# Second expert matrix applied per 128 tokens in three rounded passes, with the gates multiplied onto its output

## The diff under test

The down product of the second FFN swaps its operands: for each group of 128 tokens, the activations are the stationary matrix and `w2` streams with 128 columns, in three passes for each of an expert's two blocks, 24 passes per expert. The result has tokens on partitions, so that a VectorE instruction multiplies the gate onto it (one number per partition) and adds it to `x_tok`. The gate broadcasts, the gate multiplication on the activations, the transposes back and the copy to `yT` are gone. Gelu is computed twice from PSUM (rounded and full). VectorE and GpSimd share the low parts, one block of each expert each. The routing picks with `match_replace`. In the first layer the leaky step is ScalarE's Prelu, read from PSUM; one-hots and the causal operands have 128 rows (zeros below) instead of 16 and 32. The preparation of `w2`'s parts moves to the attention stage.

```diff
-        b_h = ([b_s0, b_s1] * 2 + [b_s0, b_h1, b_s1] * 4,
-               [b_s0, b_h1, b_s1, b_h0] * 4)
-        b_we = [[b_t, b_h0], [b_w, b_t]]
-        b_fin = [b_s0, b_s1, b_h1, b_h0]
+        b_h = ([b_s0, b_s1] * E, [b_h0, b_h1, b_s0, b_s1] * (E // 2))
+        b_e = [b_o, b_t]
+        b_fin = [b_t, b_y, b_w, b_h0]
...
-        ident_r = sb("ident_r", [SEQ, GB, SEQ], F32R)
-        causal_r = sb("causal_r", [SEQ, SEQ], F32R)
-        selp_r = sb("selp_r", [2 * E, ROUTED, P], F32R)
+        ident_r = sb("ident_r", [P, GB, SEQ], F32R)
+        causal_r = sb("causal_r", [P, SEQ], F32R)
+        selp_r = sb("selp_r", [P, ROUTED, P], F32R)
...
 GpSimd:
             for r in range(RT - 1):
                 soft_sum(1, r)
+                weight_low(1, r + 1)
...
 ScalarE:
-                nc.scalar.copy(gate_s[:, k % 2], b_h0[:]).then_inc(act_g, 1)
+                nc.scalar.activation(leaky[:, k % 2], b_h0[:], ACT.Prelu, alpha=LEAK).then_inc(act_g, 1)
...
-                nc.scalar.activation(gel[k % SLOTS], b_h[c][i][:], ACT.Gelu).then_inc(act_gel, 1)
-
-            def ffn_high(c, i):
-                k = FB * c + i
-                act.wait_ge(dve_pm, k + 1)
-                if k >= LAG:
-                    act.wait_ge(pe_y, k - LAG + 1)
-                nc.scalar.copy(p_h[:, k % LAG], pm[:, k % SLOTS]).then_inc(act_ph, 1)
+                if k >= RING:
+                    act.wait_ge(pe_y, (k - RING) // 2 + 1)
+                nc.scalar.activation(p_h[:, k % RING], b_h[c][i][:], ACT.Gelu).then_inc(act_ph, 1)
+                nc.scalar.activation(p[:, k % RING], b_h[c][i][:], ACT.Gelu).then_inc(act_gel, 1)
...
 VectorE:
-                link(dve.scalar_tensor_tensor(leaky[:, k % 2], g, LEAK, g, ALU.mult, ALU.max))
...
+            def accumulate(c, e):
+                k = E * c + e
+                dve.wait_ge(pe_y, k + 1)
+                ...
+                for g in range(GROUPS):
+                    ins = dve.scalar_tensor_tensor(x_tok[:, c, g], b_e[e % 2][:, g * D:(g + 1) * D],
+                                                   gates[:, c, g, e:e + 1], x_tok[:, c, g], ALU.mult, ALU.add)
+                ins.then_inc(dve_acc, 1)
...
 TensorE:
-                pe.matmul(banks[e % len(banks)][:], sel_r[:, e], gT[:, GT_SLOT[HALVES + c]], start=True,
-                          stop=True).then_inc(pe_wb, 1)
...
-                three(b_ov[c][:], w2_h[:, i], w2_l[:, i], p_h[:, k % LAG], p_l[:, k % LAG], i == 0, i == FB - 1,
-                      low_done(k)).then_inc(pe_y, 1)
...
+            def down_part(dst, first, c, e, g, u):
+                i = 2 * e + u
+                ph, pl = (v[:, (FB * c + i) % RING, g * P:(g + 1) * P] for v in (p_h, p_l))
+                pe.matmul(dst, ph, w2_h[:, i], start=first, stop=False, skip_group_check=True)
+                pe.matmul(dst, ph, w2_l[:, i], start=False, stop=False, skip_group_check=True)
+                return pe.matmul(dst, pl, w2_h[:, i], start=False, stop=(u == 1), skip_group_check=True)
+
+            def ffn_down(c, e):
+                down_ready(c, e)
+                for u in range(2):
+                    for g in range(GROUPS):
+                        ins = down_part(b_e[e % 2][:, g * D:(g + 1) * D], g == 0 and u == 0, c, e, g, u)
+                ins.then_inc(pe_y, 1)
...
+            ffn_down(0, 0)
+            for e in range(2, E):
+                ffn_up(0, 2 * e)
+                ffn_up(0, 2 * e + 1)
+                ...
+                ffn_down(0, e - 1)
+            ffn_up(1, 0)
+            ffn_up(1, 1)
+            ffn_down(0, E - 1)
+            for e in range(1, E):
+                ffn_up(1, 2 * e)
+                ffn_up(1, 2 * e + 1)
+                ffn_down(1, e - 1)
+            ffn_down_last()
```

More of the change, by code:

```diff
@@ L42 @@
 FB = E * F // P
-LAG = 5
-SLOTS = 4
-LOW_TURN = 3
+RING = 4
+LOW_TURN = 2
+K = 2
+ABSENT = 3e38
+CONSTS = 6
 HEADS = 16
@@ L113, in build @@
         w1_h, w1_l = sb("w1_h", [P, FB, P], F32R), sb("w1_l", [P, FB, P], F32R)
-        w2_h, w2_l = sb("w2_h", [P, FB, D], F32R), sb("w2_l", [P, FB, D], F32R)
         ident = sb("ident", [P, P])
-        ident_r = sb("ident_r", [SEQ, GB, SEQ], F32R)
-        causal = sb("causal", [SEQ, SEQ])
-        causal_r = sb("causal_r", [SEQ, SEQ], F32R)
+        ident_r = sb("ident_r", [P, GB, SEQ], F32R)
+        causal = sb("causal", [P, SEQ])
+        causal_r = sb("causal_r", [P, SEQ], F32R)
         head16 = sb("head16", [P, RT, HG])
@@ L154, in build @@
         x1_tok = sb("x1_tok", [P, HALVES, GROUPS, D])
[L155 to L159, removed]
+        p = sb("p", [P, RING, N])
+        p_h, p_l = sb("p_h", [P, RING, N], F32R), sb("p_l", [P, RING, N], F32R)
+        w2_h, w2_l = sb("w2_h", [P, FB, D], F32R), sb("w2_l", [P, FB, D], F32R)
+        gates = sb("gates", [P, HALVES, GROUPS, E])
         stat6 = sb("stat6", [P, GROUPS, 6])
@@ L177, in build @@
                              "ld_w1", "ld_w2"))
-        pool_const, pool_chain, pool_yb, pool_vx, pool_xo, pool_lo, pool_w1, pool_w2 = (
-            sem(s) for s in ("pool_const", "pool_chain", "pool_yb", "pool_vx", "pool_xo",
-                             "pool_lo", "pool_w1", "pool_w2"))
+        pool_const, pool_chain, pool_yb, pool_vx, pool_xo, pool_w1, pool_w2, pool_lo = (
+            sem(s) for s in ("pool_const", "pool_chain", "pool_yb", "pool_vx", "pool_xo", "pool_w1",
+                             "pool_w2", "pool_lo"))
         act_cols, act_x, act_proj, act_g, act_gT, act_y, act_hT, act_qk, act_exp, act_pT = (
@@ L183, in build @@
                              "act_qk", "act_exp", "act_pT"))
-        act_aT, act_re, act_gel, act_yT, act_w1, act_w2, act_wh = (
-            sem(s) for s in ("act_aT", "act_re", "act_gel", "act_yT", "act_w1", "act_w2", "act_wh"))
+        act_aT, act_re, act_gel, act_w1, act_wh = (
+            sem(s) for s in ("act_aT", "act_re", "act_gel", "act_w1", "act_wh"))
         dve_chain, dve_const, act_xh, dve_x, dve_w, dve_gu, dve_split, dve_ld, dve_hn = (
@@ L188, in build @@
                              "dve_ld", "dve_hn"))
-        dve_hl, dve_kx, dve_dif, dve_att, dve_x1, dve_pm, dve_lo, dve_out, dve_qk = (
-            sem(s) for s in ("dve_hl", "dve_kx", "dve_dif", "dve_att", "dve_x1", "dve_pm", "dve_lo",
-                             "dve_out", "dve_qk"))
+        dve_hl, dve_kx, dve_dif, dve_att, dve_x1, dve_acc, dve_gates, dve_out, dve_qk, dve_zero = (
+            sem(s) for s in ("dve_hl", "dve_kx", "dve_dif", "dve_att", "dve_x1", "dve_acc", "dve_gates",
+                             "dve_out", "dve_qk", "dve_zero"))
         pe_x, pe_cols, pe_proj, pe_g, pe_u, pe_wb, pe_down, pe_log, pe_gT, pe_hT = (
@@ L194, in build @@
                              "pe_gT", "pe_hT"))
[L195 to L198, removed]
+        pe_q, pe_k, pe_v, pe_s, pe_pT, pe_pv, pe_aT, pe_o, pe_h, pe_y, pe_last = (
+            sem(s) for s in ("pe_q", "pe_k", "pe_v", "pe_s", "pe_pT", "pe_pv", "pe_aT", "pe_o",
+                             "pe_h", "pe_y", "pe_last"))
+        act_k, act_hh, act_ph, act_w2, dve_lo = (sem(s) for s in ("act_k", "act_hh", "act_ph", "act_w2", "dve_lo"))
         act_v, act_lg, act_hn, pool_sum, dve_sum, dve_mid, dve_rs, pe_lg = (
@@ L201, in build @@
         st_out = sem("st_out")
[L203 to L212, removed]
         ORDER = [SHARED, 0, 1, 2, 3]
@@ L348, in weight_low, with ffn_low @@
                 pool.tensor_tensor(low[:, b], full[:, b], high[:, b].bitcast(F32), ALU.subtract).then_inc(dst, 1)
-            for which in range(2):
-                for n in range(FB // 4):
-                    weight_low(which, n)
+            def ffn_low(c, i):
+                k = FB * c + i
+                pool.wait_ge(act_gel, k + 1)
+                pool.wait_ge(act_ph, k + 1)
+                if k >= RING:
+                    pool.wait_ge(pe_y, (k - RING) // 2 + 1)
+                pool.tensor_tensor(p_l[:, k % RING], p[:, k % RING], p_h[:, k % RING].bitcast(F32),
+                                   ALU.subtract).then_inc(pool_lo, 1)
+            for n in range(FB // 4):
+                weight_low(0, n)
             for r in range(RT):
@@ L362, in _ @@
             spread_values(1, 3)
+            weight_low(1, 0)
             for r in range(RT - 1):
                 soft_sum(1, r)
+                weight_low(1, r + 1)
             residual_bias(1)
             residual_in(0)
-            for i in range(FB):
+            for i in range(0, FB, LOW_TURN):
                 ffn_low(0, i)
             residual_in(1)
-            for i in range(FB):
+            for i in range(0, FB, LOW_TURN):
                 ffn_low(1, i)
@@ L408, in route_T @@
                 act.wait_ge(pe_gT, j + 1)
-                nc.scalar.copy(gT[:, GT_SLOT[j]], b_rt[j][0:2 * E, :]).then_inc(act_gT, 1)
+                if j == 0:
+                    act.wait_ge(dve_zero, 1)
+                nc.scalar.copy(gT[0:2 * E, j], b_rt[j][0:2 * E, :]).then_inc(act_gT, 1)
             def y_copy(c):
```

(232 more changed lines are left out.)

124 lines of the change are left out of this document (40 added, 84 removed).

## The computation

```python
# first expert layer
gp = _leaky(jnp.einsum('th,ehm->etm', x, w_gate))
up = jnp.einsum('th,ehm->etm', x, w_up)
y_all = jnp.einsum('etm,emh->eth', gp * up, w_down)
# second expert layer
logits = hn2 @ router_w.T
rp = jax.nn.softmax(logits, axis=-1)
topw, topi = jax.lax.top_k(rp, K)
gates = jnp.sum(jax.nn.one_hot(topi, E, dtype=hn2.dtype) * topw[..., None], axis=1)
hmid = jax.nn.gelu(jnp.einsum('th,ehf->tef', hn2, w1), approximate=False)
y = jnp.einsum('tef,efh->th', hmid * gates[:, :, None], w2)
return x1 + y.reshape(s, b, h)
```

## Where the time went without the edit

| what | value |
|---|---|
| median of 3 runs | 165.57 us (158.62 to 167.45) |
| profiled execution: span | 156.3 us |
| profiled execution: a time of its own | none recorded beside the span |
| TensorE busy | 138.3 us (89%), 1328 matmuls |
| VectorE busy | 108.3 us (69%), 301 instructions |
| ScalarE busy | 86.1 us (55%), 158 instructions |
| GpSimd busy | 75.2 us (48%), 91 instructions |
| the chain that ended last | PE 63%, DVE 14%, ACT 6% |

### Profiler output for the unedited kernel

The page is one execution under the profiler, slowest core; times in us unless marked ns, Lnnn a source line. Parts: engine busy times, 40 slices in busy tenths (PEclk is TensorE's granted clock), DMA queues, the critical chain, the costliest instruction groups (busy, mean ns, idle before and its releaser), DMA issues.

```text
span 156.3 us, 3524 instructions
## 1 busy us (share of the span) xinstructions
PE 138.3 (89%) x1328; PEld 98.8 (63%) x1328; DVE 108.3 (69%) x301; ACT 86.1 (55%) x158; POOL 75.2 (48%) x91
## 2 busy tenths in 40 slices
PE   0978999997799998999999599999995999999940
PEld 0647777674577866777666366777773677667820
DVE  0597679998689796436898646994979687656520
ACT  3733666336911436743375655499791797677410
POOL 7700099900094843169609163666937056444300
PEclk9999999999999999999999957999999999999997
DMA  3667910000000000000000000000000002000002
GB/s 102 138 179 225 325 49 0 0 0 0 4 6 0 0 4 0 4 6 6 0 4 0 4 0 0 0 0 0 2 0 0 4 0 53 17 0 0 0 5 62
DMA packets 7678, 4.69 MB, mean 30 GB/s; under 512 B 2519, under 2 KB 7150, under 8 KB 7662
## 3 DMA queue, kind: packets, MB, share of 16 engines
q1 hardware_dynamic: 7110, 4.22, 9.7%
q10 hardware_dynamic: 552, 0.26, 0.6%
HBM read 3.95 MB, written 0.52 MB: 29 GB/s over the span
## 4 chain that ended last, share of the span: by engine, by line
PE 63%; DVE 14%; SPq 6%; ACT 6%; issue 5%; DMA 2%; DVEq 0%; ACTq 0%
PE b_y L1007 5%; PE b_h L946 5%; PE b_h L950 4%; PE b_h L947 4%; PE b_y L946 3%; PE b_s L946 3%; PE b_s L1079 3%; PE b_y L956 2%; DMA bo<-in_L_ffn_out_proj_b 2%; PE b_s L947 2%; PE b_s L950 2%; PE b_y L950 2%; PE b_y L947 2%; PE b_w L992 2%; PE b_o L946 2%
## 5 line engine op out<-in xcount | busy, mean ns | idle before, releaser
L341 POOL TENSOR_TENSOR p_l<-w_s,p_h 128x512 fp32r<-128x512 f32 x23 | 29.8, 1309 | 28.2 <-ACT p_h L487 28.1
L487 ACT CAST p_h<-w_s 128x512 fp32r<-128x512 f32 x32 | 19.7, 616 | 7.6 <-DVE w_s L811 7.1
L310 POOL TENSOR_TENSOR vx<-vc,vmask 128x512 f32<-128x512 f32 x8 | 10.8, 1378 | 15.8 <-ACT vc L454 15.8
L348 POOL TENSOR_TENSOR w_l<-w_s,w_h 128x512 fp32r<-128x512 f32 x8 | 12.0, 1537 | 11.8 <-ACT w_h L521 11.8
L390 ACT COPY gate_s<-b_h 128x512 f32<-128x512 f32 x10 | 5.8, 584 | 9.0 <-PE b_h L950 8.7
L683 DVE SCALAR_TENSOR_TENSOR leaky<-gate_s 128x512 f32<-128x512 f32 x10 | 8.6, 856 | 2.0 <-ACT gate_s L390 1.7
L322 POOL TENSOR_TENSOR fold<-prob 128x256 f32<-128x256 f32 x6 | 4.4, 734 | 11.3 <-ACT prob L458 11.2
L946 PE MATMUL b_s<-h_h,w_h 128*128 128x512 f32 x20 | 9.4, 470 | 0.0
L1007 PE MATMUL b_y<-wdown,mid 128*128 128x128 f32 x64 | 9.1, 285 | 0.0
L1007 PEld LDWEIGHTS b_y<-wdown,mid 128*128 128x128 f32 x64 | 7.8, 191 | 1.8 <-DVE mid L698 1.1
L811 DVE TENSOR_TENSOR w_s<-gate_s,b_w 128x512 f32<-128x512 f32 x8 | 5.4, 686 | 4.8 <-ACT gate_s L480 3.6
(11 more groups left out here) (254 smaller groups left out, 381.6 us busy)
## 6 DMA issues: line engine op xcount, KB each, us to landing
w_s<-in_L_ffn_w SPq DMA_DIRECT2D x1, 1024.0 KB, 6.6
x_tok<-in_x SPq DMA_DIRECT2D x6, 64.0 KB, 2.2
out<-w_s SPq DMA_DIRECT2D x6, 64.0 KB
wgate<-in_L_cond_w_gate SPq DMA_DIRECT2D x1, 256.0 KB, 3.3
wup<-in_L_cond_w_up SPq DMA_DIRECT2D x1, 256.0 KB, 3.7
wdown<-in_L_cond_w_down SPq DMA_DIRECT2D x1, 256.0 KB, 2.8
proj<-in_L_ffn_in_proj_w SPq DMA_DIRECT2D x1, 192.0 KB, 2.4
x_tok<-in_x ACTq DMA_DIRECT2D x2, 64.0 KB, 2.4
```

The costliest lines, as they stand in the source:

```text
L310: pool.tensor_tensor(vx[:, :, r], vc[:, :, r].unsqueeze(2).broadcast_to([P, NB, HG, HD]), vmask[:].unsqueeze(1).broadcast_to([P, NB, HG, HD]),
L341: pool.tensor_tensor(p_l[:, k % LAG], pm[:, k % SLOTS], p_h[:, k % LAG].bitcast(F32), ALU.subtract).then_inc(pool_lo, 1)
L348: pool.tensor_tensor(low[:, b], full[:, b], high[:, b].bitcast(F32), ALU.subtract).then_inc(dst, 1)
L487: nc.scalar.copy(p_h[:, k % LAG], pm[:, k % SLOTS]).then_inc(act_ph, 1)
```

## A guess before measuring

TensorE was taken to bound the kernel in the expert FFN. 10.5 - 4 - 1.5 - 1 = +4 us, taken as +3.5 for shorter VectorE waits, gave 169 us, range 160 to 180.

## On the chip

Change in run time: +9.4%.

The changed kernel took 175.12 us (median of 4 runs, 171.71 to 176.63) against 165.43 us before; the ratio is 1.094, with a 95% interval from 1.073 to 1.116. It is slower. Executions of one kernel come in a faster and a slower state, and the ratio compares fast ones alone, which is why it is not the quotient of the two medians (1.059). The profiled execution took 174.19 us, its span 172.5 us, 16.2 us longer than the 156.3 us of before.

The account below looks back on a forecast made before the run.

Parts of the forecast that it names:

- +0.66 us net of the broadcast that goes: Second FFN, per expert: +1.28 us for 24 down passes instead of six, less 0.62 us of broadcast; +10.5 us over 16 experts.
- The fast way to not slower: Expert FFN: 128-column passes stream at 0.06 us, loads hidden; expert 2.8 us, kernel about 152 us; faster 0.2, same 0.28.
- the sentence that VectorE and GpSimd have slack: Expert FFN: TensorE bounds the kernel, while VectorE and GpSimd have time to spare; no size given.
- 4 us in the first stages: First stage: eight gate broadcasts at 128 rows save 3.1 us, causal passes a little more, together 4 us.
- 1.5 us at the FFN's start: First down product no longer waits for route, transpose and broadcast, and routing is shorter: saves 1 to 2 us.
- 1 us at the end: End of the kernel: the copy to yT and the transposes go, saving 1 us.
- The far side: Slower case: half-idle TensorE could lose its full clock, or short rounded passes be slower than the load; slower overall 0.52.

## Looking back

### Why the forecast of the direction held and its size did not

The prediction said slower by 2% (169 us, +3.5 us); measured was 9.4% (interval 7.3 to 11.6%), 175.12 us, inside the range of 160 to 180 us, and the span of the profiled execution grew by 16.2 us. That 175 us lies in the range is in part luck: the range ended 14.4 us above the 165.6 us that the forecast started from, and the spans grew by more than that.

**The main cause of the measured loss is the one that was forecast, and it was sized rightly.** The swap of operands makes the activations the stationary matrix, so six passes of 512 columns per expert and half of the tokens become 24 of 128, each with its own load of 128 stationary columns. The prediction put such a pass at 0.11 us and an expert at +0.66 us net of the broadcast that goes. Measured: passes 0.11 us apart, an expert 4.08 us instead of 3.37, +0.71 us, 11.4 us over 16 experts. With w2 stationary again in 15 of the 16 experts, and everything else of the change kept, the span fell from 172.5 to 155.5 us and the ratio to 1.006; an expert then took 2.79 us, so the 24 passes cost 1.29 us more than the six, where the prediction had 1.28. That the load is what costs, and not the streaming, was shown by streaming 64 columns instead of 128: passes still 0.11 us apart, span 173.6 us. Nor is it a fixed cost of every pass: 32 passes with 32 stationary and 32 moving columns took 0.39 us together in the changed kernel. The Trainium skill ("TensorE: Matmul & The Clock Gate", section "LDWEIGHTS (loading the stationary operand)") states a load time in ns of the columns divided by 1.2; for 128 columns that makes 107 ns, an estimate from its formula. The traces agree, 0.11 us. The fast way to not slower, loads hidden behind passes of 0.06 us, did not happen.

**What failed was the sentence that VectorE and GpSimd have slack.** By busy time they have: 58% and 35% after the change. But the sum had no term for where their work stands in order, and two such places cost 11.1 us together (172.5 against 161.4 us of span; 0.85 us of it was there at the end of the first half of the first layer, 30.11 against 30.96 us, so about 10 us is theirs). With both mended the kernel took 162.9 us. Its recorded ratio is 1.023 (1.012 to 1.035), but against the lowest time of the kernel before beside it (155.64 us) it is 1.047; by spans the loss was then 5.1 us, against a forecast of 3.5.

- The low part of one block stood behind the second half's routing on VectorE. The down products are now fewer and larger units, two blocks each, and TensorE stood 2.47 us for this one; then the granted clock fell from 1.00 to 0.57 over eight us, so that a down product took 5.1 us instead of 2.7. Moving that one instruction ahead of the routing took 6.2 us off the span (0.65 us of which was there ahead of it), and the clock stayed at 1.00.
- The preparation of `w2` moved to the attention stage. A subtraction of 1.3 us on GpSimd, and a softmax sum that it pushed back, ran beside VectorE's norm, the link that TensorE waits for, and instructions of 0.28 and 0.16 us took 1.13 and 0.65 us. With the preparation made in the first stage as before, the wait for the second half's routing came 6.9 us sooner and the span was 4.9 us shorter. The stretched instructions explain 1.3 us of it directly (5.65 us from the residual sum to the norm's end, 4.3 us without them). 0.8 us was there before the attention stage. The rest is an earlier residual sum and a different time at the lower clock, which these runs do not separate. The Trainium skill ("SBUF — State Buffer", section "🔬 SBUF: two separate sides") tells of a pair of ports that a GpSimd instruction and certain VectorE instructions take in turn, each for the whole instruction: on VectorE's side those in a mode with two ports, or with two inputs in SBUF beside a GpSimd instruction that reads SBUF. The trace agrees in the ends: VectorE's 1.13 us instruction ended at 77.84 us and GpSimd's at 77.82 us, and the one of 0.65 us, which multiplies two inputs, ended at 78.53 us and GpSimd's next at 78.51 us. Whether the first, with one tensor as input, ran in such a mode the trace does not tell.
  The split into 6.2 and 4.9 us is rough, as each is a difference of two profiled executions and the changed kernel's own executions took 171.71 to 176.63 us.

**The gains.** The prediction counted 4 us in the first stages, 1.5 us at the FFN's start and 1 us at the end, 6.5 us in all. The end gave 2.8 us, more than forecast, since the copy and the transposes are gone and the last groups are summed as they finish. The wider broadcasts did shorten each broadcast and the pass behind it, from 0.42 + 0.43 us to 0.23 + 0.23 us. But VectorE's gate product came onto the chain in their place, and from TensorE's first transposes of the projections to the first layer's result the first half took 14.55 us instead of 15.55, 1.0 us of 1.6. The transfers those transposes wait for also landed 1.5 us later in the profiled execution (16.41 against 14.86 us), which is no part of the change as far as the traces tell. At the FFN's start the 1.5 us did not come: the projection of the second half's attention, which TensorE does among the first blocks, started 4.0 us later (95.87 against 91.85 us). With the preparation of `w2` back in the first stage it started at 88.8, 90.3 and 89.2 us in the three kernels so changed, 1.5 to 3 us earlier than in the kernel before, so this gain was there and the order hid it. The loss adds up roughly: 11.4 us of loads and 11.1 us of the two orders, less 6.3 us that is left for all the gains and the late transfers, makes 16.2 us.

**The far side.** The prediction allowed that a load-bound TensorE might lose its full clock. It did not: from 130 to 160 us the passes ran at a granted 1.00. The lower level came only behind waits of TensorE, of 2.47 us and others.

The Prelu on ScalarE brought no table load; there are four in the trace before and four after. Whether the leaky step and the wider one-hots alone would have made the kernel before faster was not tried.

### What to carry to other kernels

When the operands of a product are swapped, count the stationary loads and not the columns: here three passes became twelve, and a load of 128 columns set 0.11 us per pass whether 64 or 128 columns were streamed. Busy shares do not show slack in a queue that is worked in order: look for each instruction that the bottleneck engine will wait for, and at what stands in front of it, above all where units of work become larger. A short wait of TensorE can cost twice, once itself and once at the lower clock behind it.

### What the runs showed of the hardware

- The spacing of load-bound passes followed the clock: 0.11 us at the full level, 2.4 GHz, and 0.21 us at the lower one, 1.2 GHz.
- TensorE kept the full level for 30 us in which two thirds of the time (2.7 of 4.08 us) went to load-bound passes of 128 columns, and a wait of 2.47 us was followed by the lower one, in four kernels of four that had it. The same wait was followed by about one down product at the lower clock in one kernel and by two in another that differed only in what came before.
- A wait does not always bring the lower level. A wait of 2.66 us in the kernel with `w2` stationary was followed by a granted 1.00. One of 1.94 us at 91 to 93 us was followed by 0.73 (92 to 96 us) in the changed kernel, and by 1.00 in the kernel in which only a later instruction was moved.
- A broadcast from 16 rows cost 0.42 us, and the next 128-row pass took 0.43 us where others took 0.23; with 128 rows, mostly zeros, both took 0.23 us.
- Two instructions of VectorE on 128x4 numbers took four times as long (1.13 and 0.65 us against 0.28 and 0.16 us) beside a 128x512 subtraction and a 128x256 addition of GpSimd.
